# First attention of a graph network: value and skip tiles made inside the first pipeline steps instead of ahead of them

## The diff under test

The five value and skip blocks leave `l0_project` and become a function that the attention calls inside its first three steps: blocks 0 and 1 behind the scores of step 0, block 2 behind the scores of step 1, block 3 between the two transposes of step 1, and block 4 ahead of the scores of step 2. The 16 dummies of these steps are gone. VectorE adds the biases of blocks 0 and 1 behind unit 1, and those of blocks 2 to 4 behind unit 3. The wait for the end of the query and key copies stands ahead of the first scores; the wait for all values stands ahead of the first mixing. In the first layer, VectorE's joining of the log counts and the mask (L1371) no longer has the five additions in front of it.

```diff
 # TensorE
-            def attention(ubase, tbase, heads, dh, scored):
+            def attention(ubase, tbase, heads, dh, values=None):
...
-                if scored:
+                if values:
+
                     for p in range(units // 2 + 3):
+                        if p == 2:
+                            values(4)
                         if p < units // 2:
                             score_pair(p)
-
-                        keep_warm(PS[:, 4, 256:384], 12 if p == 0 else 4 if p == 1 else 0)
+                        if p == 0:
+                            values(0)
+                            values(1)
+                        if p == 1:
+                            values(2)
                         if 1 <= p <= units // 2:
                             turn_probs(2 * p - 2)
+                        if p == 1:
+                            values(3)
+                        if p == 2:
+                            values(None)
...
-                for t in range(T):
+                pe.wait_ge(qk_done, 4 * i + 4)
+
+            def l0_attention(i):
+                def values(t):
+
+                    if t is None:
+                        pe.wait_ge(vs_done, T * i + T)
+                        return
                     if t >= 2:
                         pe.wait_ge(vs_done, T * i + (t - 1))
                     for c in range(KC):
                         last = pe.matmul(Y[t % 2][0:R, :], XT[:, c, t * R:(t + 1) * R], GVS[:, c, :],
                                          start=(c == 0), stop=(c == KC - 1))
                     last.then_inc(vs_ready, 1)
-                pe.wait_ge(qk_done, 4 * i + 4)
-                pe.wait_ge(vs_done, T * i + T)
+
+                attention(20 * i, T * i, 4, 64, values)
...
 # VectorE
                         v.tensor_scalar(nmx[:, k % 2:k % 2 + 1], mx[:, k % 2:k % 2 + 1], -1.0, None, ALU.mult)\
                          .then_inc(negmax, 1)
+                    if values and k in (1, 3):
+                        values([0, 1] if k == 1 else [2, 3, 4])
...
-            def l0_project(i):
-                for t in range(T):
-                    dve.wait_ge(vs_ready, T * i + (t + 1))
-                    v.tensor_tensor(VS[:, t, :], Y[t % 2][0:R, :], rows[:, bass.ds(512 * i + W["bvs"], 512)], ALU.add)\
-                     .then_inc(vs_done, 1)
-                dve.wait_ge(vs_done, T * i + T)
-
             def l0_attention(i):
+                def values(tiles):
+                    for t in tiles:
+                        dve.wait_ge(vs_ready, T * i + (t + 1))
+                        v.tensor_tensor(VS[:, t, :], Y[t % 2][0:R, :], rows[:, bass.ds(512 * i + W["bvs"], 512)], ALU.add)\
+                         .then_inc(vs_done, 1)
+                    if tiles[-1] == T - 1:
+                        dve.wait_ge(vs_done, T * i + T)
+
...
-                attention(20 * i, T * i, 4, scores, finish)
+                attention(20 * i, T * i, 4, scores, finish, values=values)
...
             dve.wait_ge(in_small, 64)
-            l0_project(0)
             own.wait()
             for t in range(T):
                 dve.wait_ge(lnc_ln, t + 1)
                 own.step(v.tensor_tensor(LNC[:, t, :], LNC[:, t, :], M1[:, t, :], ALU.add))
...
-                l0_project(i + 1)
                 own.leave(LAYERS - 1, PER_LAYER)
```

More of the change, by code:

```diff
@@ L741, in _ @@
             with pe.Fori(0, LAYERS - 1) as i:
-                attention(20 * i, T * i, 4, 64, True)
+                l0_attention(i)
                 turn(Z, i + 1, tile_out, T * i + T)
@@ L745, in _ @@
                 l0_project(i + 1)
-            attention(20 * (LAYERS - 1), T * (LAYERS - 1), 4, 64, True)
+            l0_attention(LAYERS - 1)
             def route(k, n):
@@ L927, in gat @@
                 pe.wait_ge(es_done, esbase + heads)
-                attention(UNITS[name], TILES[name], heads, dh, False)
+                attention(UNITS[name], TILES[name], heads, dh)
             turn(Z, TURN["l1g"], ln_out, LN["l1g"] + 1, 40)
@@ L1278, in take_waits, with attention @@
                 v.sem_inc(waits_taken, 1)
-            def attention(ubase, tbase, heads, scores, finish, copies=False, join=ALU.add, scale=1.0):
+            def attention(ubase, tbase, heads, scores, finish, copies=False, join=ALU.add, scale=1.0, values=None):
                 units = T * heads
```

## What the kernel has to compute

```python
def _transformer_conv(x, src, dst, Wq, bq, Wk, bk, Wv, bv, Ws, bs):
    q = (x @ Wq + bq).reshape(N, H, Dh)
    k = (x @ Wk + bk).reshape(N, H, Dh)
    v = (x @ Wv + bv).reshape(N, H, Dh)
    score = jnp.einsum('ehd,ehd->eh', q[dst], k[src]) / np.sqrt(Dh)
    m = jax.ops.segment_max(score, dst, num_segments=N)
    ex = jnp.exp(score - m[dst])
    denom = jax.ops.segment_sum(ex, dst, num_segments=N)
    alpha = ex / denom[dst]
    out = jax.ops.segment_sum(alpha[:, :, None] * v[src], dst, num_segments=N)
    return out.reshape(N, H * Dh) + x @ Ws + bs
...
for i in range(3):
    x = _transformer_conv(x, src, dst, Wq[i], bq[i], Wk[i], bk[i], Wv[i], bv[i], Ws[i], bs[i])
    if i < 2:
        x = jax.nn.relu(_batch_norm(x, bn_gamma[i], bn_beta[i]))
```

## Where the time went without the edit

| what | value |
|---|---|
| median of 3 runs | 1266.85 us |
| profiled execution | 1267.87 us, span 1265.6 us |
| PE busy | 1130.0 us (89%) |
| DVE busy | 571.4 us (45%) |
| ACT busy | 416.4 us (33%) |
| mean granted clock of TensorE | 0.916 of full speed |
| share of the chain that ended last: PE, DVE | 73%, 13% |

### Profiler output for the unedited kernel

One profiled execution on the slowest core, in us unless ns is written; L12 is line 12 of the kernel. 1 busy time (PEld: TensorE's weight loads), 2 busy tenths in 40 slices (PEclk: granted clock), 3 DMA queues, 4 the chain that ended last, 5 costly groups with the idle time before them and its releaser, 6 DMA issues.

```text
span 1265.6 us, 21624 instructions
## 1 busy us (share of the span) xinstructions
PE 1130.0 (89%) x7848; PEld 973.7 (77%) x7848; DVE 571.4 (45%) x1764; ACT 416.4 (33%) x981; POOL 199.3 (16%) x182
## 2 busy tenths in 40 slices
PE   9999898989989999786899997976689978999995
PEld 9898575766779999665789996665588757888884
DVE  8998562534652002468620004167762425522223
ACT  1001572634533443068134441356611010122220
POOL 2000400000021002244030004155510000300003
PEclk9999999989989999879889999666678889899998
DMA  6000000000038997000099991000001000767772
GB/s 181 1 1 1 33 2 29 5 0 10 1 123 294 326 325 242 25 17 1 7 323 315 323 325 43 1 1 1 1 1 68 17 1 1 244 226 271 251 271 88
DMA packets 40984, 139.07 MB, mean 110 GB/s; under 512 B 9465, under 2 KB 24057, under 8 KB 29907
## 3 DMA queue, kind: packets, MB, share of 16 engines
q1 hardware_dynamic: 31744, 124.28, 28.2%
q0 software_dynamic: 9168, 13.83, 3.8%
HBM read 125.42 MB, written 12.61 MB: 109 GB/s over the span
## 4 chain that ended last, share of the span: by engine, by line
PE 73%; DVE 13%; POOL 3%; ACT 3%; DMA 3%; issue 3%; POOLq 0%; SPq 0%; DVEq 0%; ACTq 0%
PE PS L862 16%; PE PS L883 12%; PE PS L660 7%; PE PS L609 7%; PE PS L624 6%; PE PS L601 6%; PE PS L674 5%; PE PS L650 3%; POOL VS L519 3%; PE PS L725 2%; DVE WA L1322 2%; DMA slot_results<-row_space 1%; PE PS L772 1%; PE PS L906 1%; PE PS L810 1%
## 5 line engine op out<-in xcount | busy, mean ns | idle before, releaser
L862 PE MATMUL PS<-XB,WA 128*128 128x128 f32 (+1 forms) x1904 | 236.1, 283 | 3.3 <-ACT XB L1106 1.0
L862 PEld LDWEIGHTS PS<-XB,WA 128*128 128x128 f32 (+1 forms) x1904 | 227.1, 189 | 14.8 <-issue 7.2
L883 PE MATMUL PS<-WB,HT 128*128 128x256 f32 x748 | 173.5, 382 | 0.0
L609 PE MATMUL PS<-ident 128*128 128x128 f32 x1112 | 151.5, 303 | 5.3 <-POOL ident L464 2.2
L883 PEld LDWEIGHTS PS<-WB,HT 128*128 128x128 f32 x748 | 136.7, 190 | 21.6 <-issue 5.8
L609 PEld LDWEIGHTS PS<-ident 128*128 128x128 f32 x1112 | 147.8, 218 | 6.9 <-issue 2.2
L660 PE MATMUL PS<-ident,WB 125*125 125x125 f32 x600 | 111.6, 325 | 39.7 <-DVE WA L1322 26.7
L660 PEld LDWEIGHTS PS<-ident,WB 125*125 125x125 f32 x600 | 88.9, 220 | 59.9 <-issue 56.9
L1124 ACT ACTIVATE HT<-PS,WA 128x128 f32<-128x128 f32 x272 | 85.0, 364 | 141.4 <-PE PS L862 141.3
L1616 DVE COPY row_space<-PS 128x256 f32<-128x256 f32 x45 | 19.1, 425 | 238.2 <-PE PS L883 237.0
L1034 ACT ACTIVATE WB<-WB,nmx 125x625 f32<-125x625 f32 x120 | 97.5, 812 | 78.5 <-DVE nmx L1316 46.6
(11 more groups left out here) (289 smaller groups left out, 1267.7 us busy)
## 6 DMA issues: line engine op xcount, KB each, us to landing
WB<-in_l_w SPq DMA_DIRECT2D x34, 1024.0 KB
WA<-in_l_w SPq DMA_DIRECT2D x17, 1364.0 KB, 6.3
WA<-in_l_w SPq DMA_DIRECT2D x17, 1030.0 KB, 5.7
WA<-in_l_w SPq DMA_DIRECT2D x17, 1028.0 KB, 5.7
WB<-in_l_w SPq DMA_DIRECT2D x17, 640.0 KB
slot_results<-row_space SPq DMA_DIRECT2D x45, 128.0 KB, 5.6
row_space<-slot_rows SPq DMA_DIRECT2D x42, 128.0 KB, 2.2
slot_rows<-KT SPq DMA_DIRECT2D x1, 2176.0 KB, 21.9
```

Source lines behind the costliest of these rows:

```text
L609: pe.matmul(bank, ident[:, :], ident[:, :], start=True, stop=True)
L862: last = pe.matmul(HB[j % 2][0:w, k * SLOTS:(k + 1) * SLOTS], WA[s][:, f * n1 + at:f * n1 + at + w], XB[:, s, f, :], start=(f == 0), stop= ...
L883: last = pe.matmul(YB[:, 0:D], HT[0:w, m, 0:SLOTS], WB[s][0:w, m * D:(m + 1) * D], start=(m == 0), stop=(m == len(hid) - 1))
```

## On the chip

Change in run time: -0.7%.

The changed kernel took 1259.31 us (median of 11 runs, 1253.62 to 1262.91). Against runs of the kernel before beside it the ratio is 0.993, 95% interval 0.9911 to 0.9948: about 8.9 us of 1267 (6.6 to 11.3) are gone. The profiled execution took 1258.37 us, with a span of 1256.6 us, 9.0 us under the span before.

The account below looks back on a forecast made before the run. TensorE was taken to set the pace in each layer's attention start-up; gains of 5.1 + 5.1 + 3.2 = 13.4 us gave a predicted 1253.5 us, range 1249 to 1259.5.

Parts of the forecast that it names:

- 5.1 each: Second and third layer's start-up: tiles replace dummies and waits, 18.60 us becomes 13.5, 5.1 us less in each.
- The step that failed: First layer's start-up: log counts joined earlier, third score pair at 149.2 against 152.40, a gain of 3.2 us.
- all of TensorE's pieces at their old durations: First layer, behind the second score pair: three tiles and two transposes, 6.6 us, come before the third pair.
- one rival for all three layers: Start-ups: without dummies TensorE idles, clock halves, each 13.5 us start lasts 27, about 1294 us; no own chance, slower 0.02.
- log counts joined at 138.9: First layer, VectorE: joining log counts to the mask begins about 134.2, ends near 138.9 instead of 145.46.
- the 4.71 in the sum: First layer, VectorE: joining the log counts to the mask takes 4.71 us, which stood behind the additions.
- The stages behind should only shift: Behind the attention: the stages wait for its end and should only shift, so the whole 13.4 us is kept.
- 13.4 were forecast: Sum over the three layers' start-ups: 5.1 + 5.1 + 3.2 = 13.4 us off the path.

Follow-up runs that it names:

- the filled kernel: The changed kernel with TensorE's layer loop written out and 8 dummies behind value block 1 in the first layer alone: 1252.63 us, ratio to before 0.9899.
- the two kernels with a filled start-up: The changed kernel with 12 and 4 dummies put back, 1261.32 us; and with its loop written out and 8 dummies in the first layer alone, 1252.63 us.

## Afterwards

### Why the prediction had the way right and the size too large

**What made the kernel faster.** In the second and third layer the value and skip blocks took the place of dummy multiplications and waits, at full clock: from the second key copy to the third score pair these layers took 13.90 and 13.64 us in place of 18.40 and 18.15, 4.5 us less each. That is 9.0 of the 9.9 us that the three start-ups gave. The prediction had 5.1 each, by the same mechanism. What it left out is the hand-over from the last key copy to the first scores, 0.51 us in the second layer and 0.26 in the third; with TensorE's layer loop written out it was 0.04 us, and these layers took 13.44 and 13.43 us. In the third layer, besides, the start-up before was already 0.25 us shorter than in the second (18.15 against 18.40), and the prediction took it to be the same.

**It is neither the dummies nor the order alone.** With the dummies taken out of the kernel before, and the blocks left in front, nothing was gained in all (1267.56 us against 1267.37): TensorE waited in their place, and in two of the three layers its clock fell to half; in the third layer, where the clock stayed, 1.6 us of the 4.5 came. With the dummies put back into the changed kernel, the second and third layer took 3.57 us more each. So in these two layers the whole gain needs both: dummies out, and real work in their places. The new order with the dummies kept gains 0.9 us in each of them; there the first scores no longer stand behind the last bias additions, though no run took that wait away by itself. In the first layer the new order with the dummies kept gains 3.3 us, more than without them, and over the whole kernel it is worth 4.6 us (2.4 to 6.8) of the 8.9.

**The step that failed: the first layer.** The prediction gave it 3.2 us, with the log counts joined earlier and all of TensorE's pieces at their old durations. It counted the wait for the log counts, but put every piece of TensorE behind it at full clock, and spoke of a fall of the clock only as one rival for all three layers, with no share in the sum. Yet its own terms held an idle stretch. In the kernel before, the second score pair starts 1.26 us behind the joined log counts (145.46):

```profile
146.72 2.46 PE L650 MATMUL PS<-KT,QT 64*125 64x512 f32 x8 [1.46 <-DVE mx L1313]
```

With the log counts joined at 138.9, as forecast, that is 140.2. The key copy (to 132.2), one score pair (1.26) and two blocks (1.72 each) end near 136.9, which leaves TensorE idle for about 3 us, an estimate from the prediction's own terms. The log counts did come earlier, joined by 138.1 us in place of 145.5, yet the third score pair came only 0.91 us sooner. TensorE waited 1.93 us for the first masked scores, where the dummies had been, and then its granted clock was 0.50 (1.2 GHz) from 142 to 147 us; a value block took 3.78 us there, and the same block 1.91 in the second layer at 2.4 GHz. With 8 dummies in this stretch alone, and TensorE's layer loop written out, the clock stayed at 1.00 and the way from the key copy to the third pair took 16.74 us, against 20.05 with the loop written out and no dummies: the fall cost 3.3 us in the trace, and 3.5 us lie between the medians (1252.63 against 1256.16). The transposes behind the first layer also ran at the lower clock, 0.81 us more, and did not in the filled kernel; that they belong to the same fall is not shown (see the last section). At full clock the first layer's gain would have been 4.2 us (20.97 less 16.74), more than forecast, for the most part because the five additions that join the log counts took 3.7 us in place of the 4.71 in the sum.

The Trainium skill, "TensorE: Matmul & The Clock Gate", section "What's actually happening", says that the clock gate of the array is set by how busy the array has been recently, between half and full rate. The traces agree: the granted clock was 0.50 behind the idle 1.93 us and 1.00 where dummies filled it (idle 0.32 us left).

**The rival of the prediction came true in part.** It said that without dummies the clock could fall to half in all three start-ups and cost more than the change brings. It fell in one, and there it ate most of that layer's gain, because only in the first layer do the second scores wait for log counts that are not yet there; in the other two the blocks keep TensorE busy.

**What was left behind the attention.** The stages behind should only shift, said the prediction. In the two traces the attention ends 10.27 us earlier and the span 9.0. The difference of 1.3 us lies in small ups and downs over the later stages; in the six traces of this case the same code, from the dummies behind the attention to the end of the span, takes from 921.9 to 924.7 us, repeated runs of one kernel differ by more still (1253.62 to 1262.91 us), and what made it was not tried.

**The sum as measured:** 0.9 + 4.5 + 4.5 in the start-ups, 0.4 in the stretches between them, less 1.3 behind: 9.0 us of span, where 13.4 were forecast. The measured 1259.31 us lies 0.2 us below the range's upper end of 1259.5, and repeated runs spread over 9 us: that it lies inside the range is luck.

### What to carry to other kernels

Dummy multiplications mark places where real work can go; that pays where TensorE's own pieces are the chain that ends last. Price each place in its own layer, because the first round of a loop may wait for something that the others have long had. When dummies are taken out, look for the longest wait that they covered and keep a few there: 8 of them in one place were worth about 3.5 us here, while 16 in every layer cost 3.6 us wherever the path was full. Terms at old durations hold only at the old clock, so put a price on the lower clock beside each stretch that the change leaves idle.

### What the runs showed of the hardware that was not expected

The five additions that join the log counts took 4.71 us in the kernel before, with GpSimd's elementwise work on tiles of the same size running beside them, and 3.69 us in the kernel after, where GpSimd starts that work later and was idle meanwhile (the longest of the five before took 1.31 us, the shortest 0.80). The Trainium skill, "SBUF — State Buffer", section "Who interferes with whom", says that a VectorE instruction with two SBUF inputs contends with a GpSimd instruction that reads SBUF; the trace fits that, with 1.0 us over the five, but no run here moved GpSimd's work alone, and transfers of the next layer's weights ran in the same microseconds (DMA share 0.90 from 142 to 144).

The fall of the clock in the first layer's start-up came with a second one some 50 us later, in the transposes behind that layer, and in the two kernels with a filled start-up this second fall was absent as well. Yet the one does not bring the other: in the kernel before without its dummies the clock was 0.50 in the first layer's start-up and 1.00 in the transposes behind it.

```profile
195.00:203.00 8.00, 6.24 (x51) 5.86 (x52) 3.48 (x13) 1.64 (x2) 0.73 (x1) 1.00 0.00 0
```

Behind the second layer it is the other way round: there the clock fell in the five traces whose start-up of that layer had been at full clock (0.50 in the kernel before), and not in the one whose start-up had not. What decides over these falls stays open.
